# Residual and partial products of a ternary feed-forward split between VectorE, ScalarE and an accumulating DMA

## The edit

ScalarE, idle in the second matmul before, copies banks a and b (after m5 and m2) into two SBUF tiles (`fold`), and VectorE combines those instead of reading the banks three times each for x11 and x22; m3 and m4 wait for ScalarE's copies, m7 for VectorE's one read of bank c. ScalarE also does the scaling of the residual (x times sa plus sb), a DMA queued by GpSimd adds the projected tile from DRAM onto it in SBUF, and VectorE's `prep` is left with one addition of the biases. `prep` of tiles 2 to 5 moves behind the fold of quads 1 and 2. The sum of |W2| goes across partitions by a matmul with ones inside mm1 (group 74) instead of by a store to DRAM and a load back.

```diff
--- before.py
+++ after.py
@@ -44,6 +44,7 @@
 CUTS = [slice(0, 512), slice(512, 1024)]
 PRODUCTS = ["m1", "m5", "m2", "m6", "m3", "m4", "m7"]
 NQ = M // 2
+N_TOT2 = 74
 QUADS = list(range(1, NQ))
 W2_ORDER = list(range(3, NP)) + [0, 1, 2]
 
@@ -114,7 +115,6 @@
     out_t = nc.dram_tensor("out", [T, D], F32, kind="ExternalOutput")
 
     scr_yw = nc.dram_tensor("scr_yw", [T, D], F32)
-    scr_t = nc.dram_tensor("scr_t", [128, 1], F32)
 
     cur = [16512]
 
@@ -198,6 +198,7 @@
     b2_bc = at("b2_bc", D, F32, a_R)
     bs = [at("bs0", 16 * 512, FP8, a_XT + 16384), at("bs1", 16 * 512, FP8, a_XT),
           at("bs2", 16 * 512, FP8, a_XT + 8192)]
+    fold = [at(f"fold{i}", 512, F32, a_H0 + 12288 + 2048 * i) for i in range(2)]
     as_ = [at(f"as{i}", 16 * 128, BF16, a_H0 + 4096 * i) for i in range(3)]
     w2h = w2q8.ap().rearrange("p (i j n d) -> p j n i d", i=16, j=2, n=2, d=512)
     h0t = h[0].ap().rearrange("p (k i j t) -> p k j i t", k=4, i=16, j=2, t=128)
@@ -251,7 +252,6 @@
     thr = small("thr", 8)
     onesf = small("onesf", 128)
     dump = small("dump", 2)
-    tb = small("tb", 128)
 
     nc.const_aps.register(F32, 0.0, cst[:, 0:1])
     nc.const_aps.register(F32, 1.0, cst[:, 1:2])
@@ -300,8 +300,6 @@
         d_g2 = [sem(f"d_g2_{i}") for i in range(8)]
         d_p2 = [sem(f"d_p2_{i}") for i in range(3)]
         d_yw = [sem(f"d_yw{i}") for i in range(2)]
-        d_tot = sem("d_tot")
-        d_tb = sem("d_tb")
         d_bias = sem("d_bias")
         d_xy = [sem(f"d_xy{i}") for i in range(4)]
         d_out = [sem(f"d_out{i}") for i in range(4)]
@@ -342,6 +340,11 @@
         s_tot1 = sem("s_tot1")
         s_tot2 = sem("s_tot2")
         s_sc = sem("s_sc")
+        s_thr2 = sem("s_thr2")
+        s_copy = sem("s_copy")
+        s_xs = sem("s_xs")
+        d_acc = [sem(f"d_acc{i}") for i in range(4)]
+        s_fold = sem("s_fold")
         s_q1 = sem("s_q1")
         s_q2 = sem("s_q2")
         s_mm1 = sem("s_mm1")
@@ -434,10 +437,6 @@
                     load_w2_sum(i)
                 load_w2(0)
                 load_w2(1)
-                sy.wait_ge(s_tot2, 1)
-                sy.dma_start(scr_t.ap(), tot[:, 1:2]).then_inc(d_tot, 16)
-                sy.wait_ge(d_tot, 16)
-                sy.dma_start(tb[:, :], bc_row(scr_t, 0, 128, 128)).then_inc(d_tb, 16)
                 for n in range(2, NP - 3):
                     load_w2(n)
 
@@ -445,11 +444,10 @@
                 sy.dma_start(bo_bc[:, :], bc_row(bout, 0)).then_inc(d_bias, 16)
                 sy.dma_start(b2_bc[:, :], bc_row(b2, 0)).then_inc(d_bias, 16)
 
-                def load_xy(e):
+                def load_xr(e):
                     sl = slice(e * 128, (e + 1) * 128)
                     i = slot_of(e)
                     sy.dma_start(xr[i][:, :], x_in.ap()[sl, :]).then_inc(d_xy[i], 16)
-                    sy.dma_start(yr[i][:, :], scr_yw.ap()[sl, :]).then_inc(d_xy[i], 16)
 
                 def store(e):
                     i = slot_of(e)
@@ -460,28 +458,28 @@
                     sy.wait_ge(d_out[slot_of(e)], 16 * slot_use(e))
 
                 sy.wait_ge(s_bias, 1)
-                load_xy(0)
+                load_xr(0)
                 sy.wait_ge(s_mm1, NB * NF)
-                load_xy(1)
+                load_xr(1)
                 for e in range(2):
                     sy.wait_ge(s_ep, 2 * e + 2)
                     store(e)
                     wait_store(e)
-                    load_xy(e + 2)
+                    load_xr(e + 2)
                 for q in QUADS[:-1]:
                     sy.wait_ge(s_ep, 4 * q + 3)
                     store(2 * q + 1)
                     if q == 1:
                         sy.wait_ge(s_mm2, products_done(1, "m7"))
-                        load_xy(4)
-                        load_xy(5)
+                        load_xr(4)
+                        load_xr(5)
                     sy.wait_ge(s_ep, 4 * q + 4)
                     store(2 * q)
                     if q + 2 < NQ:
                         wait_store(2 * q + 1)
-                        load_xy(2 * q + 5)
+                        load_xr(2 * q + 5)
                         wait_store(2 * q)
-                        load_xy(2 * q + 4)
+                        load_xr(2 * q + 4)
                 sl = slice((M - 2) * 128, (M - 1) * 128)
                 i = slot_of(M - 2)
                 sy.wait_ge(s_ep, 4 * NQ - 3)
@@ -519,6 +517,17 @@
 
                 for i in range(M):
                     store_yw(i)
+                for i in range(2):
+                    gp.wait_ge(d_yw[i], 16 * 8)
+
+                def add_projection(e):
+                    i = slot_of(e)
+                    gp.wait_ge(s_xs, e + 1)
+                    gp.dma_start(xr[i][:, :], scr_yw.ap()[e * 128:(e + 1) * 128, :],
+                                 accum_op=ALU.add).then_inc(d_acc[i], 16)
+
+                for e in range(M):
+                    add_projection(e)
 
             @blk.scalar
             def _(ac):
@@ -688,6 +697,31 @@
                             abs2(done)
                             done += 1
 
+                def copy_partial(q, i, name, bank):
+                    ac.wait_ge(s_mm2, products_done(q, name))
+                    ac.activation(fold[i][:, :], quad_banks(q)[bank], AF.Copy, bias=0.0,
+                                  scale=1.0).then_inc(s_copy, 1)
+
+                def scale_residual(e):
+                    i = slot_of(e)
+                    ac.wait_ge(d_xy[i], 16 * slot_use(e))
+                    ac.activation(xr[i][:, :], xr[i][:, :], AF.Identity, bias=sb[:, e:e + 1],
+                                  scale=sa[:, e:e + 1]).then_inc(s_xs, 1)
+
+                scale_residual(0)
+                scale_residual(1)
+                for q in QUADS:
+                    if q >= 2:
+                        ac.wait_ge(s_fold, q - 1)
+                    copy_partial(q, 0, "m5", "a")
+                    copy_partial(q, 1, "m2", "b")
+                    if q <= 2:
+                        scale_residual(2 * q)
+                        scale_residual(2 * q + 1)
+                    if 1 < q < NQ - 1:
+                        scale_residual(2 * q + 2)
+                        scale_residual(2 * q + 3)
+
             @blk.vector
             def _(dv):
                 dv.memset(cst[:, 0:1], 0.0)
@@ -884,8 +918,8 @@
 
                 dv.wait_ge(s_ab2, NP)
                 dv.tensor_reduce(tot[:, 1:2], ab2[:, :], AX.X, ALU.add).then_inc(s_tot2, 1)
-                dv.wait_ge(d_tb, 16)
-                dv.tensor_reduce(tot[:, 2:3], tb[:, :], AX.X, ALU.add)
+                dv.wait_ge(s_sc, 2)
+                dv.tensor_copy(tot[:, 2:3], pA[(N_TOT2 + 4) % 8][:, 0:1]).then_inc(s_thr2, 1)
                 dv.drain()
                 set_threshold(tot[:, 2:3], 4)
                 for p in range(NP):
@@ -907,12 +941,8 @@
 
                 def prep(e):
                     i = slot_of(e)
-                    dv.wait_ge(d_xy[i], 32 * slot_use(e))
-                    dv.scalar_tensor_tensor(xr[i][:, :], xr[i][:, :], sa[:, e:e + 1],
-                                            yr[i][:, :], ALU.mult, ALU.add)
-                    dv.drain()
-                    dv.scalar_tensor_tensor(xr[i][:, :], bo_bc[:, :], sb[:, e:e + 1],
-                                            xr[i][:, :], ALU.add, ALU.add)
+                    dv.wait_ge(d_acc[i], 16 * slot_use(e))
+                    dv.tensor_tensor(xr[i][:, :], xr[i][:, :], bo_bc[:, :], ALU.add)
                     dv.drain()
 
                 def direct_out(e, n, done):
@@ -943,18 +973,17 @@
                     x11, x12 = xr[i1][:, lo], xr[i1][:, hi]
                     x21, x22 = xr[i2][:, lo], xr[i2][:, hi]
 
-                    dv.wait_ge(s_mm2, products_done(q, "m5"))
-                    dv.tensor_tensor(x11, x11, bank["a"], ALU.subtract)
-                    dv.tensor_tensor(x22, x22, bank["a"], ALU.subtract).then_inc(s_part, 1)
+                    dv.wait_ge(s_copy, 2 * q)
+                    dv.tensor_tensor(fold[0][:, :], fold[0][:, :], fold[1][:, :], ALU.add)
                     dv.drain()
-                    dv.tensor_tensor(x22, x22, bank["c"], ALU.add).then_inc(s_part, 1)
-                    if q == 1:
-                        b_sum(w2h[:, 1, 0, :, :], w2h[:, 1, 0, :, :], w2h[:, 0, 0, :, :],
-                              ALU.subtract, 1, 2).then_inc(s_bs, 1)
-                    dv.wait_ge(s_mm2, products_done(q, "m2"))
-                    dv.tensor_tensor(x11, x11, bank["b"], ALU.subtract)
+                    dv.tensor_tensor(fold[1][:, :], bank["c"], fold[0][:, :],
+                                     ALU.subtract).then_inc(s_part, 1)
+                    if q <= 2:
+                        prep(2 * q)
+                        prep(2 * q + 1)
                     dv.drain()
-                    dv.tensor_tensor(x22, x22, bank["b"], ALU.subtract).then_inc(s_part, 1)
+                    dv.tensor_tensor(x11, x11, fold[0][:, :], ALU.subtract)
```

(24 more changed lines are left out.)

## What the kernel has to compute

```python
xn = layernorm(x)
att = xn + scan(layernorm(xn)) @ W_out.T + b_out     # linear state recurrence over the 2048 tokens
h   = gelu(xn @ ternary(W1).T + b1)
ffn = h @ ternary(W2).T + b2
out = x + att + ffn
# ternary(w): s = max(mean|w|, 1e-8); clip(round(w / s), -1, 1)
```

## Where the time went without the edit

| | |
|---|---|
| time, median of 3 runs (us) | 586.3 |
| time of the profiled execution (us) | 585.78 |
| its span, slowest core (us) | 583.9 |
| spans of the eight cores (us) | 579.2 to 583.9 |
| mean granted TensorE clock of the cores | 0.979 to 0.988 |
| TensorE busy (us, share) | 554.4, 95% |
| VectorE busy (us, share) | 382.9, 66% |
| ScalarE busy (us, share) | 232.3, 40% |
| GpSimd busy (us, share) | 19.5, 3% |

### One profiled run, no edit

One profiled execution on the slowest core, in us unless ns is written; L12 is line 12 of the kernel. 1 busy time (PEld: TensorE's weight loads), 2 busy tenths in 40 slices (PEclk: granted clock), 3 DMA queues, 4 the chain that ended last, 5 costly groups with the idle time before them and its releaser, 6 DMA issues.

```text
span 583.9 us, 8867 instructions; the slowest of 8 cores (579.2 to 583.9 us)
## 1 busy us (share of the span) xinstructions
PE 554.4 (95%) x3306; PEld 279.1 (48%) x3306; DVE 382.9 (66%) x526; ACT 232.3 (40%) x301; POOL 19.5 (3%) x34
## 2 busy tenths in 40 slices
PE   5788999999999999999999999999696999999997
PEld 1475777776444444444444444444242444444443
DVE  6688888864999300000089999959948785966852
ACT  3678899987434777776434334100000000000000
POOL 6000000001000000000000000000000000000000
PEclk9799999999999999999999999999897999999999
DMA  8989989778688465570018944222046145053211
GB/s 195 205 251 322 316 279 309 262 232 292 243 313 292 144 211 185 194 272 4 6 72 271 312 154 131 72 109 108 1 123 237 72 145 216 3 214 116 101 73 72
DMA packets 21625, 104.01 MB, mean 178 GB/s; under 512 B 2982, under 2 KB 3110, under 8 KB 14672
## 3 DMA queue, kind: packets, MB, share of 16 engines
q1 hardware_dynamic: 18004, 92.10, 47.9%
q0 software_dynamic: 3280, 11.27, 6.4%
q10 hardware_dynamic: 300, 0.09, 0.1%
HBM read 89.04 MB, written 16.78 MB: 181 GB/s over the span
## 4 chain that ended last, share of the span: by engine, by line
PE 81%; DVE 8%; DVEq 3%; DMA 3%; issue 2%; ACT 2%; SPq 0%; ACTq 0%
PE pQ L1171 9%; PE pY L1171 9%; PE pX L1171 9%; PE pW L1171 9%; PE pW L1077 7%; PE pW L1187 7%; PE pQ L1187 6%; PE pX L1187 5%; PE pY L1053 5%; PE pY L1187 4%; PE pQ L1180 2%; DMA yr<-scr_yw 2%; DVE w2q L903 2%; PE pQ L1095 1%; PE pY L1180 1%
## 5 line engine op out<-in xcount | busy, mean ns | idle before, releaser
L1171 PE MATMUL pQ<-xT,w1q 128*128 128x512 bf16 x256 | 57.9, 379 | 0.6 <-DVE w1q L867 0.6
L1171 PE MATMUL pY<-xT,w1q 128*128 128x512 bf16 x256 | 57.9, 379 | 0.0
L1171 PE MATMUL pW<-xT,w1q 128*128 128x512 bf16 x256 | 57.9, 379 | 0.0
L1171 PE MATMUL pX<-xT,w1q 128*128 128x512 bf16 x256 | 57.9, 379 | 0.0
L1077 PE MATMUL pW<-woT,yT 128*128 128x512 bf16 x240 | 54.2, 379 | 0.3 <-ACT yws L609 0.3
L886 DVE TENSOR_REDUCE tot<-ab 128x1 f32<-128x16 f32 x1 | 0.2, 169 | 76.5 <-ACT junk L680 76.5
L786 DVE TENSOR_TENSOR u<-xn,gm 128x1024 bf16<-128x1024 bf16 x80 | 49.5, 684 | 0.2 <-ACT xn L560 0.2
L1053 PE MATMUL pY<-PP,u 128*128 128x128 bf16 x640 | 40.3, 225 | 0.9 <-ACT yT L602 0.9
L1171 PEld LDWEIGHTS pQ<-xT,w1q 128*128 128x128 fp8e4 x256 | 25.0, 98 | 31.0 <-issue 1.1
L1171 PEld LDWEIGHTS pX<-xT,w1q 128*128 128x128 fp8e4 x256 | 25.1, 98 | 30.2
L1171 PEld LDWEIGHTS pW<-xT,w1q 128*128 128x128 fp8e4 x256 | 25.1, 98 | 30.2
(11 more groups left out here) (171 smaller groups left out, 804.4 us busy)
## 6 DMA issues: line engine op xcount, KB each, us to landing
kr<-w SPq DMA_DIRECT2D x20, 1024.0 KB, 5.6
p<-w SPq DMA_DIRECT2D x13, 1024.0 KB, 6.9
g<-w SPq DMA_DIRECT2D x9, 1024.0 KB, 9.4
gx<-x SPq DMA_DIRECT2D x16, 512.0 KB, 7.1
scr_yw<-yws POOLq DMA_DIRECT2D x16, 512.0 KB, 8.2
xr<-x SPq DMA_DIRECT2D x16, 512.0 KB, 4.5
yr<-scr_yw SPq DMA_DIRECT2D x16, 512.0 KB, 5.7
out<-yr SPq DMA_DIRECT2D x15, 512.0 KB, 2.8
```

What stands on the lines that cost most here:

```text
L1171: inst = te.matmul(pA[n % 8], w1q8[:, f * 1024 + k * 128:f * 1024 + (k + 1) * 128], x3[:, k, :, :], start=(k == 0), stop=(k == 7))
```

## Forecast, written ahead of the run

The prediction took TensorE to bound the kernel: 586.3 us, less 14.4 for removed stops and slow products, plus some 10 given back at quads 2 and 3, made 582 us, with a range of 574 to 593.

## Measured

The kernel now needs 0.73% less time.

| | before | after |
|---|---|---|
| time, median (us) | 586.16 | 581.95 |
| ratio to before, 95% interval | | 0.9927 [0.9907, 0.9946] |
| time of the profiled execution (us) | 585.78 | 581.16 |
| its span, slowest core (us) | 583.9 | 579.6 |
| VectorE busy (us) | 382.9 | 357.1 |

The forecast was 582 us. One of the four runs of the kernel before (633.89 us) and one of the four of the fourth experiment (677.87 us, with a granted clock of 0.81 to 0.84 on four cores) were in a slower state; the medians include these two, the ratios leave them out.

A forecast was written before the change was run, and what follows sets the result against it.

The forecast's parts named there:

- What can be won: TensorE's stops before m3 and m4 (10.4 us) and slow products behind the long ones (about 4 us): at most 14.4 us.
- The stops come from residuals whose loads landed late: Before m3 and m4, VectorE, held by preparing late-landing residuals, had not taken banks a and b: 4.04, 1.24, 5.12 us.
- The early threshold: At W2's threshold, VectorE gains some time but does not hold TensorE there, so nothing was counted.
- What is given back: At m1 of quad 2 a 3 to 4 us stop, quad 3 the same or more; with slower products some 10 us.
- The terms of the forecast: From quad 1's m2 end: copies, scalings, accumulating transfer, addition, two half-width updates and first sum, about 17 us against 13.8 of products.
- A slow product behind each new stop: Behind the stops at m1 of quads 2 and 3, slower products, counted within the some 10 us given back.
- Later quads do not stop: Quads after the third prepare a quad ahead and should not stop; no time counted.
- The other side: Accumulating transfer about 16 us instead of 8: both stops grow 8 us, slot loop exceeds 24.2 us; about 600 us; slower 0.13.

The follow-up runs named there:

- the fourth experiment: Whole change, but loads of tiles 4 and 5 issued right behind m7 of quad 1 and scaled before ScalarE's quad 2 copies; 573.39 us, 0.9772 of the kernel before.
- the copies alone: Whole change, but the residual loaded in two plain loads per tile and prepared whole by VectorE; 576.03 us, ratio 0.9824 to the kernel before.

## Afterwards

### Why the prediction was right

The forecast was 582 us, and 581.95 was measured. The main cause: with ScalarE's copies TensorE goes on into m3 and m4 without waiting for VectorE, which took away 14.4 us of stops and of slow products behind them. Of this 9.9 us come back at the first products of quads 2 and 3, because the preparation of the residual now stands ahead of the sums that they read and waits for a longer chain. With the residual loaded and prepared as before and the rest of the change kept, the kernel took 576.03 us against 586.5 (ratio 0.9824): of the 10.5 us won there the accumulating DMA with ScalarE's scaling gives about 6 back. With that path, but no copies and the preparation in its old place, it took 593.28 us (1.0117).

- *What can be won: 14.4 us, three stops (10.4 us) and the slow products behind two of them (4 us).* Right. After the change none of the three stops is left. With the chain in front of the preparation begun early enough the kernel took 573.39 us, 13.1 us below its kernel before, with one stop of 0.97 us left on the slowest core. That it must be ScalarE that copies is not shown: VectorE reading the banks into tiles of its own ahead of the preparation was not run.
- *The stops come from residuals whose loads landed late.* Right for quad 2 alone, where VectorE had been idle for 7.56 us. In quad 1 it waited for no load: it had work without a gap, and sums of weights (L903) stood in front of its reads of both banks. Rows of VectorE in the kernel before, where a row without brackets had no idle time ahead of it:

```profile
402.92 4.42 DVE L903 TENSOR_TENSOR w2q<-w2q 128x4096 fp8e4<-128x4096 fp8e4 x1
407.25 1.27 DVE L911 SCALAR_TENSOR_TENSOR xr<-xr,sa,yr 128x1024 f32<-128x1024 f32 x1
...
414.80 4.42 DVE L903 TENSOR_TENSOR w2q<-w2q 128x4096 fp8e4<-128x4096 fp8e4 x1
...
438.04 1.29 DVE L911 SCALAR_TENSOR_TENSOR xr<-xr,sa,yr 128x1024 f32<-128x1024 f32 x1 [7.56 <-DMA yr<-scr_yw]
```

- *The early threshold counts nothing.* Right. With the old way through DRAM put back the kernel took 581.56 us. The threshold came 17.7 us earlier than there, and VectorE's idle time ahead of the first preparation was 20.57 us instead of 1.81.
- *What is given back: about 10 us, by new stops at the first products of quads 2 and 3.* Right in the sum, 1.16 + 6.85 us of stops and 1.9 us of a slow product, 9.9 us. That the sum came out so close is luck, since the split was off both ways: 3 to 4 us with a slow product were forecast at quad 2, and the same or a little more at quad 3. About half of it is there without the new path, too: with the residual as before, stops of 0.32 and 2.74 us and a product of 5.30 us instead of 3.61 were left on the slowest core.
  - At quad 2 the chain from the end of m2 to the restart took 15.0 us (407.26 to 422.22), not 17. The terms of the forecast add up to 16 us (at 0.7 us for a half-width update), and to 15.3 without the first copy, which is done before m2 ends. Of these, the second scaling ran while GpSimd was issuing the first transfer, and the transfer took 7.49 us instead of the 8.2 that a plain store of the same size had given as an estimate; GpSimd's 1.6 us between the scaling and the second transfer were not in the forecast.
  - At quad 3 the chain did not begin at the copies, as the forecast had it, but at the load of x, issued at 429.9 us behind a store of quad 1. ScalarE stood idle for 3.58 us behind its copies until that load landed, and the transfer took 9.34 us. With the load issued when the slot came free and the scaling put ahead of the copies, the chain left no stop at quad 3.
- *A slow product behind each new stop.* Half right: it came only behind the long one, 5.55 us instead of 3.62.
- *Later quads do not stop.* Right: their residuals are made ready a quad ahead.
- *The other side, an accumulating transfer of 16 us and about 600 us.* It did not come: the median was 6.5 us to landing, the longest that a stop waited for 9.34.

### What to carry to other kernels

An engine can be relieved and its consumer still wait longer: the preparation on VectorE shrank from two instructions of 1.3 us to one of 1.2 us, but three engines in series now stand before it, and VectorE waits for the sum of their times. Before residual work goes to an idle engine or a DMA, add up the new serial chain from the moment at which its buffer comes free to the product that needs it, and start its first load at that moment, not behind the stores that happen to stand before it in the queue: here that, with the scaling put first, took 581.95 us down to 573.39. The part to keep is the one that removes a wait of the bounding engine, here a copy of a PSUM bank of 0.6 us; an earlier result is worth nothing where the bounding engine does not wait for it, as with the threshold. Whether the accumulating DMA pays at all is open: the copies with plain loads begun early were not run.

### What the runs showed of the hardware

- The accumulating transfers kept the DMA engines busy for about twice as long per byte as the plain ones. In the part with the quads of the kernel after (396 us on), the queues' shares of the 16 engines are (packets, MB, share):

```profile
q0 software_dynamic: 2016, 7.34, 23.0%
q1 hardware_dynamic: 4176, 14.68, 22.7%
```

  That is 3.1% per MB for the accumulating queue and 1.5% for plain loads and stores. Its landing is not twice as long: 6.5 us against 3.8 for the plain load of the same size. GpSimd spends 0.86 us on each issue, against 0.53 on most of its plain stores.
- The Trainium skill, "DMA: Bandwidth & Descriptors", section "SWDGE vs HWDGE vs iDMA", has accumulation in a DMA done only by transfers that GpSimd issues. The trace agrees as far as it goes: GpSimd issues all 16 accumulating transfers here, and they are on the software queue, which carries 19.66 MB after and 11.27 before. No run here tried another engine.
- A stop of TensorE did not always cost clock. With the copies alone, 16 matmuls behind a stop of 2.09 us took 3.61 us on one core, and behind one of 2.74 us they took 5.30 on another. In the kernel before, 32 matmuls behind a stop of 2.79 us took the full-speed 7.07 us on one core, and behind one of 2.46 us they took 8.70 on another (granted clock 1.00 and 0.81 over the two), so the length of the stop alone did not decide it.
